# One table of slots for every engine's step of a chunk, in a fused Mamba and mixture-of-experts layer

**Profile.** One profiled execution on the slowest core, in us unless ns is written; L12 is line 12 of the kernel. 1 busy time (PEld: TensorE's weight loads), 2 busy tenths in 40 slices (PEclk: granted clock), 3 DMA queues, 4 the chain that ended last, 5 costly groups with the idle time before them and its releaser, 6 DMA issues.

```text
span 590.3 us, 4982 instructions
## 1 busy us (share of the span) xinstructions
PE 520.0 (88%) x1302; PEld 223.9 (38%) x1302; DVE 478.6 (81%) x640; ACT 358.8 (61%) x559; POOL 480.6 (81%) x302
## 2 busy tenths in 40 slices
PE   7767999789988999889998999879998899976996
PEld 3322443334433344344443444333443434422442
DVE  1149898898959988698977989598986989699594
ACT  3684796648774595637856496736856377642340
POOL 2456899989997799959999699968999599955571
PEclk8786899898998899889998899999998899987999
DMA  6231133443245243433436232451344235331320
GB/s 161 76 107 55 58 107 107 136 106 96 83 120 142 54 113 107 131 84 89 113 101 158 75 97 84 119 137 62 108 103 142 54 98 121 103 111 38 93 84 18
DMA packets 46746, 58.27 MB, mean 99 GB/s; under 512 B 8702, under 2 KB 22270, under 8 KB 46718
## 3 DMA queue, kind: packets, MB, share of 16 engines
q1 hardware_dynamic: 45918, 57.94, 35.8%
q10 hardware_dynamic: 704, 0.02, 0.1%
q0 software_dynamic: 96, 0.00, 0.0%
HBM read 55.33 MB, written 2.62 MB: 98 GB/s over the span
## 4 chain that ended last, share of the span: by engine, by line
PE 44%; DVE 33%; issue 10%; ACT 10%; POOL 1%; POOLq 1%; DMA 1%; DVEq 0%
DVE h_ring L779 19%; PE y_ps L993 18%; PE job_ps L885 5%; DVE bx_dve L759 5%; PE job_ps L938 4%; DVE hid L745 4%; PE job_ps L928 3%; PE job_ps L926 3%; ACT hid L594 3%; PE job_ps L932 3%; PE job_ps L890 2%; DVE hid L750 2%; DVE yz L798 2%; ACT L594 2%; ACT L541 1%
## 5 line engine op out<-in xcount | busy, mean ns | idle before, releaser
L470 POOL TENSOR_TENSOR hc<-h_ring,c_sb 128x1024 f32<-128x1024 f32 x126 | 295.9, 2366 | 24.0 <-DVE h_ring L779 19.1
L612 ACT ACTIVATE decay_ps<-dt,a_neg 128x512 f32<-128x512 f32 x256 | 172.3, 686 | 161.8 <-DVE h_ring L779 161.2
L993 PE MATMUL y_ps<-hc,ident 128*128 128x512 f32 x512 | 247.6, 611 | 0.2 <-POOL hc L470 0.2
L460 POOL TENSOR_TENSOR bx_pool<-dtu,b_sb 128x1024 f32<-128x1024 f32 x60 | 141.7, 2362 | 18.5 <-DVE h_ring L779 17.0
L993 PEld LDWEIGHTS y_ps<-hc,ident 128*128 128x128 f32 x512 | 97.7, 194 | 117.2 <-issue 112.4
L779 DVE TENSOR_TENSOR_SCAN h_ring<-decay_ps,carry,bx_dve 128x512 f32<-128x512 f32 x104 | 127.1, 1264 | 9.1 <-ACT decay_ps L612 9.1
L779 DVE TENSOR_TENSOR_SCAN h_ring<-decay_ps,carry,bx_pool 128x512 f32<-128x512 f32 x88 | 107.4, 1261 | 4.2 <-ACT decay_ps L612 4.2
L759 DVE TENSOR_TENSOR bx_dve<-b_ps,dtu 128x1024 f32<-128x1024 f32 x68 | 81.6, 1201 | 17.1 <-PE b_ps L974 16.9
L943 PE MATMUL job_ps<-xn_t,w 128*128 128x512 f32 x80 | 47.3, 674 | 24.7 <-DVE hid L745 23.0
L745 DVE TENSOR_TENSOR hid<-job_ps,hid 128x512 f32<-128x512 f32 x40 | 27.2, 681 | 39.2 <-ACT hid L594 39.2
L926 PE MATMUL job_ps<-xn_t,w_in 128*128 128x512 f32 x64 | 43.1, 792 | 9.2 <-ACT xz L541 8.4
(11 more groups left out here) (88 smaller groups left out, 489.4 us busy)
## 6 DMA issues: line engine op xcount, KB each, us to landing
c_sb<-bc_rows SPq DMA_DIRECT2D x128, 256.0 KB, 3.5
b_sb<-bc_rows SPq DMA_DIRECT2D x60, 256.0 KB, 4.5
x_t<-in_L_attn_x_dram SPq DMA_DIRECT2D x8, 256.0 KB, 5.4
x_res<-in_L_attn_x_dram SPq DMA_DIRECT2D x8, 256.0 KB, 5.8
out_dram<-out_sb SPq DMA_DIRECT2D x8, 256.0 KB, 2.2
w<-in_L_ffn_routed_w_dram SPq DMA_DIRECT2D x3, 256.0 KB, 3.0
bc_rows<-bc_sb SPq DMA_DIRECT2D x8, 64.0 KB, 1.6
w_in<-in_L_attn_W_in_dram SPq DMA_DIRECT2D x1, 256.0 KB, 3.5
```

The lines of the kernel that those rows point to most:

```text
L460: pool.tensor_tensor(bx_pool[:, i % BX_POOL_RING], dtu[:, c % 2], b_sb[:, i % B_RING].unsqueeze(1).to_broadcast([P, KD, CHUNK]), ALU.mult) ...
L470: pool.tensor_tensor(hc[:, g % Y_RING], h_ring[:, :, g % H_RING], c_sb[:, g % C_RING].unsqueeze(1).to_broadcast([P, KD, CHUNK]), ALU.mult) ...
L612: nc.scalar.activation(decay_ps[:, k], dt[:, c % 2, k], ACT.Exp, scale=a_neg[:, k, s:s + 1]).then_inc(s_decay, 1)
L993: ins = mm(y_ps[:, k], ident[:], hc[:, g % Y_RING, k], start=False, stop=(s == STATES - 1))
```

**Old kernel.**

- median of three runs: 588.09 us (588.06 to 589.23)
- the profiled execution: 592.08 us, span 590.3 us
- granted clock of TensorE, share of full: 0.932
- TensorE busy: 520.0 us (88%)
- VectorE busy: 478.6 us (81%)
- GpSimd busy: 480.6 us (81%)
- ScalarE busy: 358.8 us (61%)
- chain that ended last: TensorE 44%, VectorE 33%, issue 10%, ScalarE 10%

**Task.**

```python
def mamba(x, W_in, b_in, W_x, b_x, W_dt, b_dt, W_out, b_out, A_log, D_param):
    xz = x @ W_in + b_in                        # 128 -> 2 * 256
    x_proj, z = jnp.split(xz, 2, axis=-1)
    u = _silu(x_proj)
    A = -jnp.exp(A_log)                         # 256 x 16
    Bm, Cm = jnp.split(u @ W_x + b_x, 2, axis=-1)   # 16 states each
    dt = jax.nn.softplus(u @ W_dt + b_dt)
    def step(h, inp):
        u_t, dt_t, B_t, C_t = inp
        h = h * jnp.exp(dt_t[..., None] * A) + (dt_t * u_t)[..., None] * B_t[:, None, :]
        return (h, jnp.einsum('bds,bs->bd', h, C_t) + D_param * u_t)
    y = scan over the tokens of a sequence(step) * _silu(z)
    return y @ W_out + b_out

def experts(x, router_w, router_b, routed_w1, routed_w3, routed_w2, shared_w1, shared_w3, shared_w2):
    logits = x @ router_w + router_b            # 8 experts, top 2, gates = softmax of the two
    expert = lambda w1, w3, w2: (silu(x @ w1) * (x @ w3)) @ w2      # hidden width 64
    return sum over routed(gate * expert) + sum over the 2 shared(expert)

xn = _layernorm(x)                              # x: (2, 2048, 128) f32
out = x + mamba(xn, ...) + experts(xn, ...)
```

**Change tried.** Each step now has its own slot number on its own engine, counted from the slot in which the chunk's front begins; before, some were tied to each other (VectorE's and ScalarE's steps stood one or two slots behind TensorE's). A step of chunk c with number w is put at turn c - 1 + w // 16, slot w % 16. The first chunk and the last two have numbers of their own for some steps. Against before, for a chunk in the middle: the statistics of the rows go from 2 to 4 on VectorE, GpSimd's part of them from 2 to 3, the normalising on ScalarE from 4 to 6. GpSimd's reading of the top two goes from 8 to 9. The SiLU of the input projection goes from 10 to 9, the x projection (X0) from 11 to 10, the first dt projection (D0) from 12 to 11. The experts' second projections, the gates' spreading and VectorE's products with them (hid, gated) go one slot later. The SiLU of the experts' rows stays at 20. y is finished at 40, before at 39. The output projections stood at 46, 47 and 48 (O0 and O1, O2 and O3, O4 and the scan's) and stand at 47 (O0 to O2), 48 and 49; the output is turned at 50 as before, added at 52 (51) and sent at 56 (52). The transposed rows have two buffers in place of one, the ring of states has 8 in place of 12, the ring of products 7 in place of 6. A second way to form y (turned) is in the program, but never taken.

```diff
 DVE_C_LAST = [13, 15]
-C_RING, Y_RING, B_RING, BX_DVE_RING, BX_POOL_RING, H_RING = 4, 6, 2, 3, 2, 12
+C_RING, Y_RING, B_RING, BX_DVE_RING, BX_POOL_RING, H_RING = 4, 7, 2, 3, 2, 8
 CARRY = 4
 assert H_RING % CARRY == 0 and STATES % CARRY == 0
 N_FIRST, N_SECOND, N_WEIGHTS, N_SMALL = 3, 1 + PARTS, 11, 4
@@ -40,63 +40,65 @@
 
 
 
-SLOT = {"T0": 6, "R0": 7, "Z0": 8, "Z1": 8, "Z2": 9, "Z3": 10, "X0": 11, "D0": 12, "D1": 13, "--": 14,
-        "O0": 14, "A0": 17, "A1": 17, "P0": 18, "A2": 18, "A3": 18, "A4": 19, "M0": 19, "M1": 20,
-        "G0": 20, "M2": 20, "G1": 21, "G2": 21, "M3": 21, "G3": 22, "M4": 22}
-SLOT_FIRST = {"T0": 6, "Z0": 8, "Z1": 8, "R0": 9, "X0": 11, "D0": 12, "D1": 13, "--": 14, "Z2": 15, "Z3": 15,
-              "A0": 17, "A1": 17, "A2": 18, "A3": 18, "A4": 19, "M0": 19, "M1": 20,
-              "G0": 20, "M2": 20, "G1": 21, "G2": 21, "M3": 21, "G3": 22, "M4": 22}
+
+TENSOR = {"T0": 6, "R0": 7, "Z0": 8, "Z1": 8, "Z2": 8, "Z3": 9, "X0": 10, "D0": 11, "D1": 13, "--": 14, "A0": 17,
+          "A1": 18, "A2": 18, "A3": 18, "A4": 19, "M0": 20, "M1": 20, "G0": 21, "M2": 21, "G1": 22, "G2": 22, "M3":
+          22, "G3": 23, "M4": 23, "O0": 47, "O1": 47, "O2": 47, "O3": 48, "O4": 49, "OS": 49, "P0": 50}
+TENSOR_MORE = {"less1": 13, "less2": 15, "back": 38}
+VECTOR = {"stats": 4, "top": 8, "gate1": 10, "dt0": 14, "dt1": 15, "hid0": 21, "hid1": 21, "gated0": 21, "hid2": 22,
+          "gated1": 22, "gated2": 22, "hid3": 23, "gated3": 24, "hid4": 24, "yz": 40, "add": 52}
+SCALAR = {"norm": 6, "xnt": 7, "ratio": 9, "silu_xz": 9, "save": 10, "part1": 11, "part2": 14, "part3": 15, "soft0":
+          13, "soft1": 14, "skip": 17, "up0": 18, "up1": 19, "up2": 19, "up3": 19, "up4": 20, "silu_up": 20, "read_y":
+          40, "rows": 50}
+POOL = {"rstd": 3, "diff": 9, "gates": 10, "dtu0": 14, "dtu1": 15}
+SYNC = {"load_x": -7, "save_bc": 11, "residual": 35, "send": 56}
+WHEN = {**TENSOR, **TENSOR_MORE, **VECTOR, **SCALAR, **POOL, **SYNC}
+OUT_JOBS = ["O0", "O1", "O2", "O3", "O4", "OS", "P0"]
+FRONT_JOBS = [job for job in TENSOR if job not in OUT_JOBS]
+
+TENSOR_FIRST = {"T0": 4, "Z0": 12, "Z1": 12, "R0": 9, "X0": 12, "D0": 12, "D1": 12, "--": 14, "Z2": 14, "Z3": 15}
+WHEN_FIRST = {**TENSOR_FIRST}
+FRONT_JOBS_FIRST = list(TENSOR_FIRST) + [job for job in FRONT_JOBS if job not in TENSOR_FIRST]
+
+WHEN_BEFORE_LAST = {"O0": 38, "O1": 38, "O2": 40, "O3": 40, "O4": 41, "OS": 43, "rows": 44, "P0": 44, "add": 45,
+                    "send": 48, "residual": 41}
+WHEN_LAST = {"O0": 30, "O1": 30, "O2": 30, "O3": 30, "O4": 30, "OS": 39, "rows": 39, "P0": 43, "add": 43, "send": 44,
+             "residual": 32}
 JOB_BANKS = 3
 
 LOAD_B, SPREAD_B, BX, DECAY, SCAN, KEEP, LOAD_C, TIMES_C, SUM = 0, 0, -1, -3, -4, -4, -4, -5, -8
-
-STATS, RSTD, NORM, FINISH_Y, TOP2, DIFF, RATIO, TOTAL, GATES, SILU_XZ = 2, 2, 4, 7, 8, 8, 9, 10, 10, 10
-SAVE_BC, PART_1, REST_1, PART_2, REST_2, PART_3, DTU, SILU_UP = 13, 12, 13, 14, 15, 15, (14, 15), 19
-LOAD_X = 8
-
-
-def out_steps(c):
-
-    if c == CHUNKS - 1:
-        return {"e0": (c, 12), "e1": (c, 13), "e2": (c, 14), "scan": (c + 1, 8), "read": (c + 1, 8),
-                "turned": (c + 1, 9), "add": (c + 1, 9), "send": (c + 1, 10), "residual": (c + 1, 0)}
-    if c == CHUNKS - 2:
-        return {"e0": (c + 1, 8), "e1": (c + 1, 8), "e2": (c + 1, 9), "scan": (c + 1, 9), "read": (c + 1, 10),
-                "turned": (c + 1, 10), "add": (c + 1, 11), "send": (c + 1, 12), "residual": (c + 1, 7)}
-    return {"e0": (c + 1, 14), "e1": (c + 1, 15), "e2": (c + 2, 0), "scan": (c + 2, 0), "read": (c + 2, 1),
-            "turned": (c + 2, 2), "add": (c + 2, 3), "send": (c + 2, 4), "residual": (c + 1, 7)}
-
-
-EXPERT_STEPS = {"e0": (0, 1), "e1": (2, 3), "e2": (4,)}
-OUT_STEPS = [out_steps(c) for c in range(CHUNKS)]
-
-
-def out_at(step, turn, slot):
-
-    return next((c for c in range(CHUNKS) if OUT_STEPS[c][step] == (turn, slot)), None)
-
-
-def slots_of(n):
-    return SLOT_FIRST if n == 0 else SLOT
 
 
 def real(c):
     return 0 <= c < CHUNKS
 
 
+def when(c, step):
+    if c == 0 and step in WHEN_FIRST:
+        return WHEN_FIRST[step]
+    if c == CHUNKS - 2 and step in WHEN_BEFORE_LAST:
+        return WHEN_BEFORE_LAST[step]
+    if c == CHUNKS - 1 and step in WHEN_LAST:
+        return WHEN_LAST[step]
+    return WHEN[step]
+
+
+def due(step, turn, slot):
+
+    return next((c for c in range(CHUNKS) if when(c, step) == (turn + 1 - c) * STATES + slot), None)
+
+
+def jobs_due(turn, slot):
+
+    return [(c, job) for jobs_of, jobs_of_first in ((FRONT_JOBS, FRONT_JOBS_FIRST), (OUT_JOBS, OUT_JOBS))
+            for c in range(CHUNKS) for job in (jobs_of_first if c == 0 else jobs_of)
+            if when(c, job) == (turn + 1 - c) * STATES + slot]
+
+
 def job_order():
 
-    order = []
-    for turn in range(-1, CHUNKS + 1):
-        for slot in range(STATES):
-            for n, at in ((turn, slot + STATES), (turn + 1, slot)):
-                if real(n):
-                    order += [(n, job) for job, s in slots_of(n).items() if s == at and job not in ("O0", "P0")]
-            for step, job in (("e0", "O0"), ("turned", "P0")):
-                c = out_at(step, turn, slot)
-                if c is not None:
-                    order.append((c, job))
-    return order
+    return [(c, job) for turn in range(-1, CHUNKS + 2) for slot in range(STATES) for c, job in jobs_due(turn, slot)
+            if job not in ("O1", "O2", "O3", "O4", "OS")]
 
 
 ORDER = job_order()
...
-        xn_t = sb("xn_t", [P, CHUNK])
+        xn_t = sb("xn_t", [P, 2, CHUNK])
...
-        turns = range(-1, CHUNKS + 1)
+        turns = range(-1, CHUNKS + 2)
...
-                    if slot == RSTD and real(n):
-                        inverse_deviation(n)
-                    if slot == DIFF and real(n):
-                        second_less_first(n)
-                    if slot == GATES and real(n):
-                        gates(n)
-                        if n == 0:
+                    if (c := due("rstd", turn, slot)) is not None:
+                        inverse_deviation(c)
+                    if (c := due("diff", turn, slot)) is not None:
+                        second_less_first(c)
+                    if (c := due("gates", turn, slot)) is not None:
+                        gates(c)
+                        if c == 0:
                             make_selectors()
-                    if slot in DTU and real(n):
-                        dt_times_u(n, DTU.index(slot))
+                    for k in range(KD):
+                        if (c := due(f"dtu{k}", turn, slot)) is not None:
+                            dt_times_u(c, k)
...
-                    if out_at("read", turn, slot) is not None:
-                        out_rows(out_at("read", turn, slot))
-                    if real(turn):
-                        for j in range(ET):
-                            if SLOT[f"A{j}"] + 1 == slot + STATES:
-                                expert_up(turn, j)
-                        if slot + STATES == SILU_UP + 1:
-                            silu_up(turn)
-                    if real(n):
-                        if slot == NORM:
-                            normalise(n)
-                        if slot == SLOT["T0"] + 1:
-                            transposed_rows(n)
-                        if slot == RATIO and n > 0:
-                            gate_ratio(n)
-                        if slot == SILU_XZ and n == 0:
-                            input_projection(n, 0, ACT.Silu)
-                            input_projection(n, 1, ACT.Silu)
-                            nc.scalar.preload_act_table_set(EXP_LN_SET)
+                    if (c := due("read_y", turn, slot)) is not None and turned(c):
+                        read_y(c)
+                    if (c := due("rows", turn, slot)) is not None:
+                        out_rows(c)
+                    for j in range(ET):
+                        if (c := due(f"up{j}", turn, slot)) is not None:
+                            expert_up(c, j)
+                    if (c := due("silu_up", turn, slot)) is not None:
+                        silu_up(c)
+                    if (c := due("norm", turn, slot)) is not None:
+                        normalise(c)
+                    if (c := due("xnt", turn, slot)) is not None:
+                        transposed_rows(c)
+                    if (c := due("ratio", turn, slot)) is not None and c > 0:
+                        gate_ratio(c)
+                    if (c := due("silu_xz", turn, slot)) is not None:
+                        for m in range(KD if c == 0 else 2 * KD):
+                            input_projection(c, m, ACT.Silu)
+                        nc.scalar.preload_act_table_set(EXP_LN_SET)
+                        if c == 0:
                             decay_rates()
-                            gate_ratio(n)
-                        if slot == SILU_XZ and n > 0:
-                            for m in range(2 * KD):
```

(185 more changed lines are left out.)

19 lines of the change are left out of this document (9 added, 10 removed).

**Predicted.** Three engines with a fixed order of work were taken to bound the kernel. Overlapping savings of 3.6 us per chunk for seven chunks, 25 us, and 1 us at the start gave 588.1 - 26 = 562 us, between 551 and 577.

**Outcome.** The kernel now needs 6.0% less time.

| | before | after |
|---|---|---|
| median, run side by side | 588.66 us (588.06 to 589.40, 4 runs) | 552.75 us (552.13 to 554.78, 4 runs) |
| ratio | | 0.9395, 95% interval 0.9367 to 0.9424 |
| profiled execution, span | 592.08 us, 590.3 us | 552.31 us, 550.5 us |
| first y finished | 120.9 us | 115.7 us |
| six middle chunks, from there | 411.6 us, 68.6 each | 386.0 us, 64.3 each |

The kernel is faster by 35.9 us. The three stretches come from the starts of VectorE's product that finishes y, of which there are eight.

What follows compares the result with a forecast made beforehand.

Steps and rivals of the forecast that it cites:

- The wait for the experts' SiLU: VectorE's first gated product, one slot later: about 3.6 us of scanning cover the 4.9 us wait per chunk, 1.3 stay.
- The prediction had named the normalising too: Normalising leaves the slot behind the experts' SiLU on ScalarE, so the next decay comes sooner; no size given.
- The later finishing of the output: Finishing the output one slot later unties VectorE from TensorE, worth under 1 us.
- GpSimd's wait for the top two: GpSimd waits 4.8 us per chunk; one slot later a 2.36 us product comes first, so about half goes.
- seven like chunks of 65.9 us: Average chunk time before; VectorE works 59.8 and GpSimd 60.1 us of it, the missing 6 us are waits in fixed slots.
- The rival: Input projection's SiLU a slot earlier, GpSimd awaiting later statistics: 3 us each per chunk, about 596 us; slower had chance 0.04.
- The rings: The shorter ring of states should not bind: VectorE's scans run about three states ahead of GpSimd's products, eight slots stay.

**Why the prediction was right on the side and short in size.**

The prediction was 562 us, the kernel took 552.75: 36 us won where 26 were forecast. Its side and its limits held (VectorE and GpSimd each have 60 us of work for a chunk, and the cycle stayed above that), but the reasons behind the 26 us hold only in part. Of the 26, 25 were booked on seven chunks, and the six middle chunks did give 25.6 to 27.1 us. That the sums are so near is luck: they were booked on one wait, and it took two groups of steps together to win them.

**The main cause.** The middle chunks went from 68.6 us each to 64.3 (64.1 from scan to scan). Of the 39.8 us between the two profiles they hold 27.1, the start 5.6 and the end 7.1; some 3 us of the start belong to a low clock in the one profiled execution of before. The cycle is a loop over four engines: TensorE's full stretch of front and output jobs, VectorE's adding of the turned output and its scan, ScalarE's decay, copy and experts' SiLU, then VectorE's products with the experts' rows, which free the PSUM banks for the next front. Two groups of slots shorten it. With the experts' products and the normalising put back, the kernel after lost 21 us (575.25 us, ratio 0.9759), and a middle chunk took 66.9 us; with the output steps put back, it lost 21 us as well (576.14 us, ratio 0.9755), and a middle chunk took 67.7 us. The two losses add up to 42 us, more than the whole 36, and to 6.0 us a middle chunk, more than its 4.3: each group pays fully only where the other has been made. Added one after the other to the kernel before, the experts' steps gave 6 us, the normalising 6 more, and the output steps 9 more.

**The wait for the experts' SiLU costs 4.9 us per chunk and falls to 1.3: the wait was right, its price was not.** It fell from 39.2 us in all to 7.1, further than forecast. But the prediction booked the 3.6 us as saved time. With this step alone (and the second buffer that it needs) the kernel took 583.71 us, and a middle chunk went from 68.6 to 68.1 us: VectorE's wait for the SiLU fell to 11.7 us in all, and its wait for the decay rose from 17.2 to 34.7. The wait had moved to the next scan, whose decay stood on ScalarE behind the table load (1.28 us) and the normalising (1.65 us). This is the step that failed: a wait was taken for the length of the loop. The prediction had named the normalising too, without a price; with it the same kernel took 577.53 us.

**The later finishing of the output is worth under 1 us: wrong by far.** The trace before has 0.93 us of VectorE waiting for the turned output in each chunk, and that looks like its price. But the link closed a loop: with the output steps alone put back the wait is 1.79 us, and a middle chunk takes 3.4 us more. Against that kernel, the experts' SiLU starts 4.5 us behind the turned output in the kernel after and no longer 5.5, the finishing of y (1.13 us) leaves the chain, and TensorE, which waits 1.39 and not 2.52 us just ahead of the input projections, runs these and the skip matmuls in 6.3 us and not in 7.6, at a granted clock of 0.73 and not 0.60 of full (a mix of its two levels, 2.4 and 1.2 GHz). That adds up to the 3.4 us.

**GpSimd's wait for the top two falls by half: it fell by more, and earned nothing that was shown.** It went from 38.1 to 7.7 us. GpSimd has next to no share in the chain that ended last (0% after), so its waits look like slack; this slot was not tried by itself.

**The last two chunks were not in the sum.** The prediction took seven like chunks of 65.9 us, an average that holds the short last stretch; a middle chunk took 68.6, so that 8.5 and not 6 us of it lay above VectorE's and GpSimd's work. From the first scan of the last chunk to the last scan of all it was 66.9 us before and 59.7 after. With the old output steps of the last two chunks it was 63.2, and the kernel took 556.68 us: after, VectorE waits 1.32 us for B, in that kernel 4.75 us (6.85 before), where all five of the experts' projections stand ahead of it in TensorE's queue. The remaining 3.7 us are near what a middle chunk gave; they were not traced further.

**The rival, an earlier SiLU of the input projection and later statistics, would cost 3 us each: the first wait is real, the loss isn't.** VectorE now waits 4.80 us behind this SiLU in a middle chunk (1.63 before), 3.2 us more, as feared. Yet with these steps at their old slots the kernel took 556.71 us, 3 us slower; the matmuls behind the SiLU start sooner too, but which of them pays was not shown. The statistics' wait on GpSimd rose from 5.5 to 9.9 us in all. With the experts' steps and the normalising added to the kernel before it was 31.9 us, and the kernel was faster all the same (577.53 us). It was a cost with the experts' products at their old slots: then GpSimd waited 53.7 us, and the kernel took 587.97 us, where with the statistics and the normalising put back too it took 575.25. The prediction's price for this rival doesn't follow from its terms: twice 3 us for seven chunks are 42 us, and 562 + 42 is 604 us and not 596.

**The rings.** No scan waits for GpSimd's products in either trace, so the 8 states of the ring do not bind (where a product begins, the scans have finished 1 to 4 states more, 2 on the mean, in both). GpSimd waited once for a product's place before (3.0 us) and not at all after, with 7. The rings were not run apart. The second buffer of transposed rows was not run apart either, and it is no side matter: the experts' last projection now stands in the slot in which ScalarE writes the next chunk's rows.

**What stays open.** About 14 us by the ratios lie between the kernel before with the experts' steps, the normalising and the output steps changed (568.41 us) and after. The input projection's steps are 3 of it, the last two chunks' 3, and the finishing of y, by its 1.13 us in the chain, 6 or 7; the first chunk's steps (554.12 us when put back) can't be told from nothing, and the rest, with the rings and the routing steps, was not separated.

**What to carry to other kernels.**

In a pipeline of in-order queues a wait tells where a loop closes, not what it costs. Write down the loop through all engines, with what each queue holds between two links, and ask of a move which piece leaves the loop; then the next link that would hold is the price. A short wait (0.9 us here) can close a loop worth 3 us a turn, and moves that share a loop have to be tried together: one group alone gave 6 us, and two that each cost 21 us to undo gave 36 with the rest. When undoing one part, look for a collision that the kernel before did not have.

**What the runs showed of the hardware.**

VectorE's small comparison for the routing (both inputs in SBUF) ended with GpSimd's product, whatever its own work. In the kernel before, then the product of GpSimd beside it:

```profile
269.90 1.67 DVE L733 TENSOR_TENSOR pick<-iota,top_f 128x64 f32<-128x64 f32 x1
```

```profile
269.13 2.36 POOL L460 TENSOR_TENSOR bx_pool<-dtu,b_sb 128x1024 f32<-128x1024 f32 x1
```

It ran until 271.57, GpSimd until 271.49. In both traces together 13 of the 16 comparisons ran beside a product of GpSimd, and each ended 0.08 or 0.09 us behind it; the three that ran beside none took 0.20 to 0.23 us. After, the same comparison began at 251.94 beside a product of GpSimd that ended at 252.35, and took 0.49 us. VectorE's scans, which read the decay from PSUM, took 1.26 us each beside the same products. The Trainium skill says so in "SBUF — State Buffer", section "SBUF: two separate sides": a VectorE instruction with two SBUF inputs and a GpSimd one that reads SBUF share a port pair under an exclusive lock, and the loser waits for the whole instruction. The traces agree, with 0.08 us between the two ends. So a slot also decides this wait: the eight comparisons took 12.4 us in all before and 5.5 after, which is 6.9 of the 7.4 us by which VectorE's busy time fell. It can't be the main cause: with the experts' steps and the normalising put back they took 1.6 us, less than after, and the kernel 575.25.

A change of ScalarE's table took 1.28 us, and the next activation began 0.01 us behind it (in the kernel before, table load at 309.38, SiLU at 310.67). The Trainium skill has 1283 ns for the load itself in "ScalarE: Activation LUTs", section "What ACT_TABLE_LOAD costs", which agrees, and adds a drain of about 1380 ns; here the copy ahead ended at 309.37, the load began 0.01 us later, and no such time lies on either side of the load. The measurement decides.
